# The node features staged in the second row block's score slots, two of their units split ahead of the exponentials, and the third adjacency slot loaded at once

## The chip, the cores and the metric

One core of one Trainium2 chip. The metric is device microseconds (us) of one execution; three executions of the kernel before gave a median of 934.59 us.

## The reference, cut to what matters

```python
# x (6144, 128) f32; adj (6144, 6144) int32, about one entry in 400 is 1
# v = L0_gnn_input (6144, 128) f32; w = L0_gnn_weight (128, 128) f32
h = jnp.maximum(layernorm(x), 0.0)
anchor_adj = jnp.einsum('md,de,ne->mn', h, w, v)
scores = jnp.where(adj > 0, anchor_adj, -2**32 + 1)
atten = softmax(scores / 0.07, axis=1)
out = x + atten @ v
```

## The kernel before, in words

The 6144 rows of x are cut into 48 row blocks r of 128 rows, two of them a pair j. The 6144 columns of a row block's scores are 6 units u of 1024 columns, a unit two tiles a of 512. The main loop is one counter G that every engine walks through in its own program: at step G, TensorE computes one 512-column half of the scores of row block G // 12, so a row block takes 12 steps. What belongs to (r, u, a) later is placed by fixed offsets from G, and engines meet only at semaphores. Each engine runs its instructions strictly in program order, and so does the queue of SyncE (SP), which issues every DMA.

**The stages of one unit.** TensorE multiplies in three float16 passes (L520 to L522). VectorE has turned the int32 adjacency unit in place into a mask (`make_mask`, L825), then adds it to the scores and writes them to a slot of `probs` (`add_mask`, L844), from which ScalarE makes exponentials in place (`exponent`, L669). Scores use two PSUM halves, so TensorE's scores of a unit wait for `masked_done` of the unit two before it. Half of the tiles are transposed on TensorE (L532), then split into a high and a low float16 part by ScalarE (`split_hi`, L651) and VectorE (`split_lo`, L865). The other half is split first (`plane_hi` on ScalarE, L661; `plane_lo` on GpSimd, L455) and transposed by DMA (`turn_planes`, L355). These are called tiles d0, d1, ... in the order of their splitting: the first six (d0 to d5) belong to row block 0, d6 to d12 to row block 1. `planes` has 6 buffers, so `plane_hi` of tile d waits for the DMA transpose of tile d-6. TensorE multiplies all transposed tiles with V (L557, L559).

**V.** `v_pair` holds V as a high and a low float16 part. Before the main loop the six units of V are loaded into `v_stage`, transposed on TensorE, multiplied with W into `ut_hi` and `ut_lo`, and their largest magnitudes give the scale `v_scale` (`scale_v`). Only then can V be split: for units 0 and 1 (`V_BY_POOL`) ScalarE scales in place and rounds (L703, L705) and GpSimd subtracts (`v_remainder`, L445, four pieces a unit); for units 2 to 5 ScalarE rounds (L707) and VectorE makes the low part (`v_last`, L872). `SPLIT_V` gives the steps: before, ScalarE splits units 0 to 5 at steps 13, 15, 17, 19, 23 and 27, each behind an exponential, and `v_last` runs one step later.

**Slots of the adjacency.** `adj_in` has three slots of one row block (3 MB). Before, slot 2 (`V_ADJ`) is `v_stage`. So row blocks 0 to 3 alternate between slots 0 and 1, and slot 2 is first loaded for row block 4. `load_adj(1)` is issued ahead of the loop; `load_adj(2)` waits until row block 0 is masked, `load_adj(3)` is at step 25 behind the masking of row block 1, `load_adj(4)` at step 30 (`STEPS + 6`) behind the last readers of `v_stage`, `load_adj(5)` at step 37 behind the masking of row block 2, and so on every 12 steps. In SP's program the DMA transposes lie between these loads by their own steps.

**Slots of the scores.** `probs` has 12 slots of one unit. Slots 0 to 5 hold V transposed (`vt`) before they take row block 0's scores; row block 1 takes slots 6 to 11.

Of the kernel before, what the change touches and what calls it, by code (L numbers as in the profile page):

```python
# [8 lines left out]
F32 = mybir.dt.float32  # L9
# [12 lines left out]
LOWEST = -3.0e38  # L22
# [7 lines left out]
ADJ_RING = 3  # L30
# [4 lines left out]
X_BLOCKS = 8  # L35
# [3 lines left out]
def gnn_attention(nc, x, adj, inp, weight, out):  # L39
# [13 lines left out]
    RB = M // P  # L53
    PAIRS = RB // 2
    UNITS = N // UNIT
    STEPS = 2 * N // BANK
    HALF = STEPS // 2
# [12 lines left out]
    Q_TURN = 12  # L70
    Q_SCALE = 13
    END = STEPS * (PAIRS - 1) + FINISH + 2
    SPLIT_V = {HALF + 1: 0, HALF + 3: 1, HALF + 5: 2, HALF + 7: 3, HALF + 11: 4, HALF + 15: 5}
    V_BY_POOL = 2
    LATE = (6, 4, 2)
    VT_SLOT = 0
    V_ADJ = 2
    U_RING = 4
    U_BY_POOL = HALF - 2
    W_STEPS = 1  # L80
# [58 lines left out]
    for G in range(1, STEPS * PAIRS, 2):  # L139
# [3 lines left out]
        r, u = G // HALF, (G % HALF) // 2  # L143
        slot[r, u], old[r, u] = free.pop(0)
        busy.append((HALF * r + TURN + late(r) + PER_UNIT * (u + 1), slot[r, u], (r, u)))

    adj_slot = {r: r % V_ADJ if r < 4 else (r + 1) % ADJ_RING for r in range(RB)}
    adj_count = {r: sum(1 <= i <= r and adj_slot[i] == adj_slot[r] for i in range(RB)) for r in range(RB)}  # L150
    adj_before = {r: max((i for i in range(r) if adj_slot[i] == adj_slot[r]), default=None) for r in range(RB)}

    with ExitStack() as ctx:  # L153
        def sb(name, shape, dt):
# [114 lines left out]


        vt = probs[:, VT_SLOT:VT_SLOT + UNITS, :].rearrange("p u n -> p (u n)")
        v_stage = adj_in[:, V_ADJ].rearrange("p u n -> p (u n)").bitcast(F32)


        u_stage = planes[:].rearrange("p s h c k -> p (s h c k)").bitcast(F32)
# [13 lines left out]
        def blocks_of(rows):  # L289

            return rows.rearrange("(t p b) n -> t b p n", p=P, b=X_BLOCKS)
# [21 lines left out]
        @block.sync  # L313
        def _(sp):
            def load_x(t):
                if t >= X_RING:
                    sp.wait_ge(out_ready, X_PAIRS * (t - X_RING + 1))
                sp.dma_start(x_in[:, t % X_RING], x.rearrange("(t p b) d -> t p b d", p=P, b=X_BLOCKS)[t]
                             ).then_inc(x_loaded, 16)

            def load_first_x():
                sp.dma_start(x_in[:, 0, :2], pairs_of(x)[0, 0]).then_inc(first_x_loaded, 16)

            def load_rest_of_first_x():
                sp.dma_start(x_in[:, 0, 2:], x.rearrange("(t p b) d -> t p b d", p=P, b=X_BLOCKS)[0, :, 2:]
                             ).then_inc(x_loaded, 16)

            def load_first_adj(u):

                sp.dma_start(adj_in[:, 0, u], blocks_of(adj)[0, 0, :, u * UNIT:(u + 1) * UNIT]  # L330
                             ).then_inc(first_adj_loaded[u], 16)

            def load_v(u):
                cu = UNIT // P
                sp.dma_start(v_stage[:, u * UNIT:(u + 1) * UNIT].rearrange("p (c d) -> p c d", d=D),
                             inp.rearrange("(c p) d -> p c d", p=P)[:, u * cu:(u + 1) * cu, :]
                             ).then_inc(v_loaded[u], 16)

            def load_adj(r):

                if adj_before[r] is not None:
                    sp.wait_ge(masked_done, UNITS * (adj_before[r] + 1))
                elif adj_slot[r] == V_ADJ:
                    sp.wait_ge(v_lo_done, V_BY_POOL)
                    sp.wait_ge(v_last_done, UNITS - V_BY_POOL)
                sp.dma_start(adj_in[:, adj_slot[r]].rearrange("p u n -> p (u n)"),
                             blocks_of(adj)[r // X_BLOCKS, r % X_BLOCKS]
                             ).then_inc(adj_loaded[adj_slot[r]], 16)

            def turn_planes(r, u, a):  # L350
                d = dma_tile[r, u, a]
                sp.wait_ge(plane_lo_done, d + 1)
                if d >= TURNED_RING:
                    sp.wait_ge(pv_done, place[dma_tiles[d - TURNED_RING]] + 1)
                sp.dma_start_transpose(planes_t[:, d % TURNED_RING].rearrange("p h c m -> p (h c) m"),  # L355
                                       planes[:, d % PLANE_RING].rearrange("p h c k -> p (h c k)")
                                       ).then_inc(planes_turned[d % TURNED_RING], 16)

            def store_out(j):
                sp.wait_ge(out_ready, j + 1)  # L360
                sp.dma_start(pairs_of(out)[j // X_PAIRS, j % X_PAIRS], out_sb[:]).then_inc(out_stored, 16)

            sp.dma_start(w_sb[:], weight).then_inc(w_loaded, 16)
            load_first_x()
            load_v(0)
            for u in range(1, UNITS):
                load_v(u)
                load_first_adj(u - 1)
            load_first_adj(UNITS - 1)
            load_rest_of_first_x()  # L370
            load_adj(1)
            for G in range(END):
                j, g = divmod(G, STEPS)
                for r in range(2, RB):
                    if G == (HALF * (adj_before[r] + 1) + 1 if adj_before[r] is not None else STEPS + 6):
                        load_adj(r)
                for r, u, a in tiles_at(G, split_step):
                    if crosses(r, u, a):
                        turn_planes(r, u, a)
                t, odd = divmod(j + 2, X_PAIRS)  # L380
                if g == 0 and odd == 0 and 1 <= t and X_PAIRS * t < PAIRS:
                    load_x(t)
                for jj in range(PAIRS):
                    if G == finish_step(jj) + 1:
                        store_out(jj)
            sp.wait_ge(out_stored, 16 * PAIRS)

        @block.gpsimd
        def _(pool):
# [71 lines left out]
            for h in range(U_BY_POOL):  # L461
                ut_remainder(h)
            normalise(1)
            for G in range(HALF, END):
                j, g = divmod(G, STEPS)
                if SPLIT_V.get(G, UNITS) < V_BY_POOL:
                    v_remainder(SPLIT_V[G])
                for r, u, a in tiles_at(G, split_step):
                    if crosses(r, u, a):
                        plane_lo(r, u, a)  # L470
                if j >= 1 and g == NORMALISE and j < PAIRS - 1:
                    normalise(j + 1)
                if g == Q_SCALE + 1 and j < PAIRS - 1:
                    split_h(j + 1)
# [159 lines left out]
        def _(act):  # L634
# [41 lines left out]
            def copy_vt(h):  # L676
                act.wait_ge(vt_ready, h + 1)
                nc.scalar.copy(vt[:, h * BANK:(h + 1) * BANK], ps_vt(h)).then_inc(vt_copied, 1)
# [34 lines left out]
            for h in range(HALF):  # L713
                split_ut(h)
                if h + 2 < HALF:
                    copy_vt(h + 2)
            for G in range(HALF, END):
                j, g = divmod(G, STEPS)
                for r, u, a in tiles_at(G, turn_step):
                    if not crosses(r, u, a):  # L720
                        split_hi(r, u, a)
                for r, u in at(G, EXP, PER_UNIT, UNITS):
                    exponent(r, u)
                if G in SPLIT_V:
                    split_v(SPLIT_V[G])
                for r, u, a in tiles_at(G, split_step):
                    if crosses(r, u, a):
                        plane_hi(r, u, a)
                if g == Q_SCALE and j + 1 < PAIRS:
                    scale_h(j + 1)  # L730

        @block.vector
        def _(dve):
# [84 lines left out]
            def make_mask(n):  # L818
                r, u = divmod(n, UNITS)
                if r == 0:  # L820
                    dve.wait_ge(first_adj_loaded[u], 16)
                else:
                    dve.wait_ge(adj_loaded[adj_slot[r]], 16 * adj_count[r])
                part = adj_in[:, adj_slot[r], u, :]
                nc.vector.tensor_scalar(part.bitcast(F32), part, 0.0, MASKED, ALU.is_le, ALU.mult  # L825
                                        ).then_inc(mask_ready, 1)

            def add_mask(r, u):
# [12 lines left out]
                        dve.wait_ge(plane_lo_done, crossed[-1] + 1)  # L841
                elif VT_SLOT <= slot[r, u] < VT_SLOT + UNITS:
                    dve.wait_ge(ut_ready, 2 * (slot[r, u] - VT_SLOT) + 2)
                nc.vector.tensor_tensor_reduce(  # L844
                    out=probs[:, slot[r, u], :], in0=ps_scores[:, n % 2, :],
                    in1=adj_in[:, adj_slot[r], u, :].bitcast(F32), scale=s_unscale[:, u:u + 1], scalar=LOWEST,
                    op0=ALU.add, op1=ALU.max, accum_out=unit_max[:, r % 2, u:u + 1]).then_inc(masked_done, 1)

            def row_max(r):
# [83 lines left out]
            for G in range(HALF, END):  # L933
# [7 lines left out]
                for r, u, a in tiles_at(G, turn_step):  # L941
                    if not crosses(r, u, a):
                        split_lo(r, u, a)
                if SPLIT_V.get(G - 1, 0) >= V_BY_POOL:
                    v_last(SPLIT_V[G - 1])
                if j < PAIRS and g % 2 == 1:
                    add_mask(G // HALF, (G % HALF) // 2)
# [24 lines left out]
```

## Time and profile before

| | |
|---|---|
| median of 3 runs | 934.59 us (931.26 to 937.0) |
| the profiled execution | 931.49 us, of which the profile's span is 929.7 us |
| TensorE busy | 907.4 us (98%), its granted clock 0.991 of full speed on average |
| VectorE, ScalarE, GpSimd busy | 863.6, 711.0, 617.6 us |
| HBM read | 157.35 MB; all DMA 261 GB/s on average |

The profile names engines PE (TensorE matmul), PEld (its weight loads), DVE (VectorE), ACT (ScalarE), POOL (GpSimd) and SP or SPq (SyncE's queue). L12 is line 12 of the kernel. Times in the rows are us from the span's start, unless marked ns. What stands behind an arrow in brackets is the idle time of the engine just before an instruction and what ended it.

### The profile page before, as it was taken

To read this page: it belongs to the slowest core of one execution; us is meant where nothing else is said; L and a number is where in the kernel's file an instruction comes from. 1 tells how busy PE (TensorE), PEld (TensorE's weight loads), DVE (VectorE), ACT (ScalarE), POOL (GpSimd) and SP (SyncE) were. 2 spreads that over 40 slices of the span, in tenths; PEclk is the share of its full clock that TensorE was granted. 3 is DMA by queue.
4 is the path that set the end of the run, shared out by engine and by line. 5 is a ranking of instruction groups with operands and counts; after the bars stand their busy time and mean duration, and the time that the engine had idled before them with its cause. 6 is when DMAs were issued, how large, how long until landed. Compare 5 with 4: busy or idle time off the path is not lost.

```text
span 929.7 us, 21339 instructions
## 1 busy us (share of the span) xinstructions
PE 907.4 (98%) x7563; PEld 671.0 (72%) x7563; DVE 863.6 (93%) x1614; ACT 711.0 (76%) x1244; POOL 617.6 (66%) x868
## 2 busy tenths in 40 slices
PE   8778999999999999999999999999999999999998
PEld 6345777777777777777777777777777777777777
DVE  6897799999999999999999999999999999999994
ACT  6776668778787787778777877877877788777776
POOL 4676557577676676665766866757757758667552
PEclk9978999999999999999999999999999999999999
DMA  9669999999999999999999999999999999999954
GB/s 310 259 189 274 296 256 249 283 273 265 264 263 320 256 238 288 290 266 251 320 270 252 286 310 267 258 304 257 258 292 288 251 257 292 278 250 253 240 100 77
DMA packets 344889, 242.90 MB, mean 261 GB/s; under 512 B 327760, under 2 KB 337232, under 8 KB 338768
## 3 DMA queue, kind: packets, MB, share of 16 engines
q1 hardware_dynamic: 344784, 241.55, 102.2%
q8 instruction: 60, 0.98, 0.4%
q14 instruction: 45, 0.37, 0.1%
HBM read 157.35 MB, written 3.15 MB: 173 GB/s over the span
## 4 chain that ended last, share of the span: by engine, by line
PE 89%; DMA 1%; ACT 1%; DVE 0%; issue 0%; DVEq 0%; ACTq 0%
PE ps_out L557 26%; PE ps_out L559 13%; PE ps_scores L520 12%; PE ps_scores L521 12%; PE ps_scores L522 12%; PE ps_pt L532 12%; DMA planes_t<-planes 1%; PE ps_out L487 1%; ACT pt_hi L651 0%; ACT probs L669 0%; DVE pt_lo L865 0%; DVE out_sb L894 0%; DVE out_sb L900 0%; DVEq L153 0%; ACT planes L661 0%
## 5 line engine op out<-in xcount | busy, mean ns | idle before, releaser
L455 POOL TENSOR_TENSOR planes<-probs,planes 128x256 f16<-128x256 f32 x618 | 489.9, 818 | 266.0 <-ACT planes L661 265.8
L844 DVE CUSTOM_DVE_ANT_0 probs<-ps_scores,adj_in,s_unscale 128x1024 f32<-128x1024 f32 x288 | 366.9, 1274 | 7.9 <-PE ps_scores L522 4.4
L669 ACT ACTIVATE probs<-probs,exp_bias 128x1024 f32<-128x1024 f32 x288 | 331.6, 1152 | 8.3 <-DVE exp_bias L859 7.7
L651 ACT CAST pt_hi<-ps_pt 128x512 f16<-128x512 f32 x267 | 156.1, 585 | 161.3 <-PE ps_pt L532 159.9
L825 DVE TENSOR_SCALAR adj_in<-adj_in 128x1024 f32<-128x1024 int32 x288 | 263.0, 913 | 0.0
L557 PE MATMUL ps_out<-v_pair,planes_t 128*128 128x256 f16 x1236 | 237.2, 273 | 0.0
L520 PE MATMUL ps_scores<-ut_hi,h_hi 128*128 128x512 f16 x576 | 220.1, 382 | 9.7 <-DVE unit_max L844 9.0
L559 PE MATMUL ps_out<-v_pair,planes_t 128*128 128x128 f16 x1236 | 220.8, 219 | 0.0
L521 PE MATMUL ps_scores<-ut_lo,h_hi 128*128 128x512 f16 x576 | 220.0, 382 | 0.0
L522 PE MATMUL ps_scores<-ut_hi,h_lo 128*128 128x512 f16 x576 | 219.7, 381 | 0.0
L865 DVE TENSOR_TENSOR pt_lo<-ps_pt,pt_hi 128x512 f16<-128x512 f32 x267 | 182.1, 683 | 36.2 <-ACT pt_hi L651 35.9
L661 ACT CAST planes<-probs 128x512 f16<-128x512 f32 x309 | 188.4, 617 | 32.9 <-DMA planes_t<-planes 24.9
L557 PE MATMUL ps_out<-v_pair,pt_hi 128*128 128x256 f16 x1068 | 205.0, 273 | 0.7 <-DVE pt_lo L865 0.5
L559 PE MATMUL ps_out<-v_pair,pt_lo 128*128 128x128 f16 x1068 | 190.9, 219 | 0.0
L532 PEld LDWEIGHTS ps_pt<-ident,probs 128*128 128x128 f32 x1068 | 133.5, 142 | 55.6 <-issue 6.5
L532 PE MATMUL ps_pt<-ident,probs 128*128 128x128 f32 x1068 | 161.6, 274 | 4.7 <-DVE pt_lo L865 4.7
L557 PEld LDWEIGHTS ps_out<-v_pair,planes_t 128*128 128x128 f16 x1236 | 121.2, 98 | 16.2
L557 PEld LDWEIGHTS ps_out<-v_pair,pt_hi 128*128 128x128 f16 x1068 | 104.8, 98 | 38.5 <-DVE pt_lo L865 1.2
L559 PEld LDWEIGHTS ps_out<-v_pair,planes_t 128*128 128x128 f16 x1236 | 121.2, 98 | 8.4
L559 PEld LDWEIGHTS ps_out<-v_pair,pt_lo 128*128 128x128 f16 x1068 | 104.7, 98 | 27.3 <-issue 0.5
L522 PEld LDWEIGHTS ps_scores<-ut_hi,h_lo 128*128 128x128 f16 x576 | 56.7, 98 | 69.1 <-issue 1.9
L520 PEld LDWEIGHTS ps_scores<-ut_hi,h_hi 128*128 128x128 f16 x576 | 56.6, 98 | 24.1 <-DVE unit_max L844 11.8
(74 smaller groups left out, 482.8 us busy)
## 6 DMA issues: line engine op xcount, KB each, us to landing
adj_in<-adj SPq DMA_DIRECT2D x47, 3072.0 KB, 11.2
planes_t<-planes SPq DMA_TRANSPOSE x309, 3.9
adj_in<-v SPq DMA_DIRECT2D x6, 512.0 KB, 7.5
adj_in<-adj SPq DMA_DIRECT2D x6, 512.0 KB, 8.4
y<-out_sb SPq DMA_DIRECT2D x24, 128.0 KB, 2.6
x_in<-x SPq DMA_DIRECT2D x5, 512.0 KB, 4.1
x_in<-x SPq DMA_DIRECT2D x1, 384.0 KB, 8.2
x_in<-x SPq DMA_DIRECT2D x1, 128.0 KB, 2.3
```

Source lines behind the costliest of these rows:

```text
L455: last = nc.gpsimd.tensor_tensor(planes[:, s, 1, c:c + 2], tile_of(r, u, a)[:, c:c + 2], planes[:, s, 0, c:c + 2], ALU.subtract)
L520: nc.tensor.matmul(dst, h_hi[:, j % 2, rows_of], ut_hi[:, cols], start=True, stop=False)
L521: nc.tensor.matmul(dst, h_hi[:, j % 2, rows_of], ut_lo[:, cols], start=False, stop=False)
L522: last = nc.tensor.matmul(dst, h_lo[:, j % 2, rows_of], ut_hi[:, cols], start=False, stop=True)
L532: last = nc.tensor.transpose(ps_pt[:, t % 2, c, :], tile_of(r, u, a)[:, c, :], ident[:])
L557: nc.tensor.matmul(acc, high[:, s, c, :], v_pair[:, ch].rearrange("p h d -> p (h d)"), start=(p == first_of[j] and c == 0), stop=False)
L559: last = nc.tensor.matmul(acc[:, :D], low[:, s, c, :], v_pair[:, ch, 0, :], start=False, stop=(p == last_of[j] and c == CH_TILE - 1))
L661: nc.scalar.copy(planes[:, d % PLANE_RING, 0], tile_of(r, u, a)).then_inc(plane_hi_done, 1)
L669: nc.scalar.activation(piece, piece, ACT.Exp, bias=exp_bias[:, r % 2:r % 2 + 1], scale=1.0, accum_out=unit_sum[:, r // 2 % 2, r % 2, u:u + ...
L825: nc.vector.tensor_scalar(part.bitcast(F32), part, 0.0, MASKED, ALU.is_le, ALU.mult).then_inc(mask_ready, 1)
L844: nc.vector.tensor_tensor_reduce(out=probs[:, slot[r, u], :], in0=ps_scores[:, n % 2, :], in1=adj_in[:, adj_slot[r], u, :].bitcast(F32), s ...
L865: nc.vector.tensor_tensor(pt_lo[:, t % PT_RING], ps_pt[:, t % 2], pt_hi[:, t % PT_RING], ALU.subtract).then_inc(pt_lo_done, 1)
```

## The change

V is loaded into the six `probs` slots that row block 1's scores take (`V_SLOT = 6`) and not into an adjacency slot. So `add_mask(1, u)` has to wait for the last reader of V's unit u. ScalarE splits V's units 0 and 1 ahead of the main loop, GpSimd makes their low parts there too, and the units 2 to 5 are split at steps 15, 17, 19 and 21. Row block r's adjacency goes to slot r % 3; the loads of row blocks 1 and 2 are issued at once, then row block 3's at step 13, 4's at step 25, 5's at step 37 and so on. The dictionaries `adj_slot`, `adj_count` and `adj_before` go.

```diff
-    SPLIT_V = {HALF + 1: 0, HALF + 3: 1, HALF + 5: 2, HALF + 7: 3, HALF + 11: 4, HALF + 15: 5}
+    SPLIT_V = {HALF + 3: 2, HALF + 5: 3, HALF + 7: 4, HALF + 9: 5}
-    V_ADJ = 2
+    V_SLOT = 6
-    adj_slot = {r: r % V_ADJ if r < 4 else (r + 1) % ADJ_RING for r in range(RB)}
...
-        v_stage = adj_in[:, V_ADJ].rearrange("p u n -> p (u n)").bitcast(F32)
+        v_stage = probs[:, V_SLOT:V_SLOT + UNITS, :].rearrange("p u n -> p (u n)")
...
             def load_adj(r):
-                if adj_before[r] is not None:
-                    sp.wait_ge(masked_done, UNITS * (adj_before[r] + 1))
-                elif adj_slot[r] == V_ADJ:
-                    sp.wait_ge(v_lo_done, V_BY_POOL)
-                    sp.wait_ge(v_last_done, UNITS - V_BY_POOL)
...
+                s = r % ADJ_RING
+                if r >= ADJ_RING:
+                    sp.wait_ge(masked_done, UNITS * (r - ADJ_RING + 1))
...
-            load_adj(1)
+            for r in range(1, ADJ_RING):
+                load_adj(r)
             for G in range(END):
                 j, g = divmod(G, STEPS)
-                for r in range(2, RB):
-                    if G == (HALF * (adj_before[r] + 1) + 1 if adj_before[r] is not None else STEPS + 6):
-                        load_adj(r)
+                r, odd = divmod(G - 1, HALF)
+                if odd == 0 and ADJ_RING <= r + ADJ_RING - 1 < RB:
+                    load_adj(r + ADJ_RING - 1)
...
             normalise(1)
+            for u in range(V_BY_POOL):
+                v_remainder(u)
             for G in range(HALF, END):
                 j, g = divmod(G, STEPS)
-                if SPLIT_V.get(G, UNITS) < V_BY_POOL:
-                    v_remainder(SPLIT_V[G])
...
                 if h + 2 < HALF:
                     copy_vt(h + 2)
+            for u in range(V_BY_POOL):
+                split_v(u)
             for G in range(HALF, END):
...
                 elif VT_SLOT <= slot[r, u] < VT_SLOT + UNITS:
                     dve.wait_ge(ut_ready, 2 * (slot[r, u] - VT_SLOT) + 2)
+                else:
+                    v = slot[r, u] - V_SLOT
+                    dve.wait_ge(vt_ready, 2 * v + 2)
+                    if v < V_BY_POOL:
+                        dve.wait_ge(v_lo_done, v + 1)
+                    else:
+                        dve.wait_ge(v_last_done, v - V_BY_POOL + 1)
...
-                if SPLIT_V.get(G - 1, 0) >= V_BY_POOL:
+                if G - 1 in SPLIT_V:
                     v_last(SPLIT_V[G - 1])
```

## Rows read from the trace of the kernel before

**Rows 1.** Busy time by stretches: stretch, length, each engine (instructions), clock, DMA share, GB/s.

```profile
40.00:60.00 20.00, 12.32 (x60) 5.92 (x58) 17.41 (x27) 18.44 (x30) 14.18 (x17) 0.83 0.53 166
60.00:80.00 20.00, 18.86 (x135) 12.70 (x136) 19.55 (x37) 14.76 (x28) 18.03 (x25) 0.91 0.95 308
80.00:100.00 20.00, 15.47 (x112) 11.20 (x110) 11.15 (x17) 8.84 (x18) 7.61 (x11) 0.83 1.09 278
...
140.00:180.00 40.00, 40.00 (x342) 29.76 (x340) 38.83 (x74) 31.49 (x55) 27.64 (x38) 1.00 1.07 263
```

**Rows 2.** TensorE's timeline, first matmul behind each gap: start, us, what, [idle before].

```profile
49.25 0.61 PE L520 MATMUL ps_scores<-ut_hi,h_hi 128*128 128x512 f16 x1 [4.76 <-DVE unit_max L844]
...
60.78 0.61 PE L520 MATMUL ps_scores<-ut_hi,h_hi 128*128 128x512 f16 x1 [2.03 <-DVE unit_max L844]
...
88.67 1.09 PE L532 MATMUL ps_pt<-ident,probs 128*128 128x128 f32 x4 [4.53 <-DVE pt_lo L865]
```

**Rows 3.** The chain that ended last, at 73 us: start, us, what.

```profile
73.23 13.39 DMA planes_t<-planes
```

**Rows 4.** SP's queue in order of time: start, us, what was issued.

```profile
57.55 0.58 SPq L346 DMA_DIRECT2D adj_in<-adj  x1
...
72.68 0.51 SPq L346 DMA_DIRECT2D adj_in<-adj  x1
73.23 14.26 SPq L355 DMA_TRANSPOSE planes_t<-planes  x4
87.53 0.57 SPq L346 DMA_DIRECT2D adj_in<-adj  x1
```

**Rows 5.** ScalarE's timeline, 31 to 41 us and at 86 us.

```profile
31.24 0.69 ACT L686 ACTIVATE ut_hi<-ps_out,u_scale 128x512 f16<-128x512 f32 x1 [0.82 <-PE ps_out L502]
36.86 1.15 ACT L669 ACTIVATE probs<-probs,exp_bias 128x1024 f32<-128x1024 f32 x1 [4.93 <-DVE exp_bias L859]
...
38.01 1.13 ACT L703 ACTIVATE adj_in<-adj_in,v_scale 128x1024 f32<-128x1024 f32 x1
39.18 1.05 ACT L705 CAST v_pair<-adj_in 128x1024 f16<-128x1024 f32 x1
...
86.69 0.62 ACT L661 CAST planes<-probs 128x512 f16<-128x512 f32 x1 [5.73 <-DMA planes_t<-planes]
```

**Rows 6.** Landing of the transposes issued at 50 to 125 us, and of the load issued at 16.72.

```profile
DMA to landing us min/median/max: 3.0/3.6/13.4
...
adj_in<-adj SPq DMA_DIRECT2D x1, 3072.0 KB, 15.1
```

**Rows 7.** Busy time in stretches of 2 us (columns as in rows 1).

```profile
60.00:62.00 2.00, 1.22 (x3) 0.51 (x4) 1.93 (x7) 0.74 (x2) 1.19 (x2) 0.65 0.98 393
...
94.00:96.00 2.00, 2.00 (x18) 1.49 (x16) 0.28 (x2) 0.65 (x2) 0.00 (x0) 0.81 1.09 393
```

**Rows 8.** GpSimd's timeline, 34 to 47 us, and line 445's durations (min/median/max, ns).

```profile
34.22 2.11 POOL L421 TENSOR_SCALAR h_norm<-x_in,moments,rstd 128x128 f32<-128x128 f32 x2
40.30 3.01 POOL L445 TENSOR_TENSOR v_pair<-adj_in,v_pair 128x256 f16<-128x256 f32 x4 [3.97 <-ACT v_pair L705]
...
44.35 2.56 POOL L445 TENSOR_TENSOR v_pair<-adj_in,v_pair 128x256 f16<-128x256 f32 x4
...
L445 POOL TENSOR_TENSOR v_pair<-adj_in,v_pair x8: 670/674/1122, 40.3 to 46.2; 128x256 f16<-128x256 f32 x8
```

**Rows 9.** VectorE's timeline, 37 to 66 us.

```profile
37.57 1.28 DVE L844 CUSTOM_DVE_ANT_0 probs<-ps_scores,adj_in,s_unscale 128x1024 f32<-128x1024 f32 x1
...
39.62 1.28 DVE L844 CUSTOM_DVE_ANT_0 probs<-ps_scores,adj_in,s_unscale 128x1024 f32<-128x1024 f32 x1
...
46.24 1.75 DVE L872 SCALAR_TENSOR_TENSOR v_pair<-adj_in,v_scale,v_pair 128x1024 f16<-128x1024 f32 x1 [2.37 <-ACT v_pair L707]
...
59.47 1.25 DVE L844 CUSTOM_DVE_ANT_0 probs<-ps_scores,adj_in,s_unscale 128x1024 f32<-128x1024 f32 x1
...
64.96 1.27 DVE L872 SCALAR_TENSOR_TENSOR v_pair<-adj_in,v_scale,v_pair 128x1024 f16<-128x1024 f32 x1
```

**Rows 10.** Waits of 120 to 880 us: who for whom, us in total, times, longest.

```profile
ACT planes L661 <- DMA planes_t<-planes: 19.2, 17, 3.1
```

More of the change, by code:

```diff
@@ L145, in gnn_attention @@
         busy.append((HALF * r + TURN + late(r) + PER_UNIT * (u + 1), slot[r, u], (r, u)))
-    adj_slot = {r: r % V_ADJ if r < 4 else (r + 1) % ADJ_RING for r in range(RB)}
-    adj_count = {r: sum(1 <= i <= r and adj_slot[i] == adj_slot[r] for i in range(RB)) for r in range(RB)}
-    adj_before = {r: max((i for i in range(r) if adj_slot[i] == adj_slot[r]), default=None) for r in range(RB)}
     with ExitStack() as ctx:
@@ L339, in load_adj @@
             def load_adj(r):
-                if adj_before[r] is not None:
-                    sp.wait_ge(masked_done, UNITS * (adj_before[r] + 1))
-                elif adj_slot[r] == V_ADJ:
-                    sp.wait_ge(v_lo_done, V_BY_POOL)
-                    sp.wait_ge(v_last_done, UNITS - V_BY_POOL)
-                sp.dma_start(adj_in[:, adj_slot[r]].rearrange("p u n -> p (u n)"),
-                             blocks_of(adj)[r // X_BLOCKS, r % X_BLOCKS]
-                             ).then_inc(adj_loaded[adj_slot[r]], 16)
+                s = r % ADJ_RING
+                if r >= ADJ_RING:
+                    sp.wait_ge(masked_done, UNITS * (r - ADJ_RING + 1))
+                sp.dma_start(adj_in[:, s].rearrange("p u n -> p (u n)"), blocks_of(adj)[r // X_BLOCKS, r % X_BLOCKS]
+                             ).then_inc(adj_loaded[s], 16)
             def turn_planes(r, u, a):
@@ L822, in make_mask @@
                 else:
-                    dve.wait_ge(adj_loaded[adj_slot[r]], 16 * adj_count[r])
-                part = adj_in[:, adj_slot[r], u, :]
+                    dve.wait_ge(adj_loaded[r % ADJ_RING], 16 * (r // ADJ_RING + (1 if r % ADJ_RING else 0)))
+                part = adj_in[:, r % ADJ_RING, u, :]
                 nc.vector.tensor_scalar(part.bitcast(F32), part, 0.0, MASKED, ALU.is_le, ALU.mult
@@ L843, in add_mask @@
                     dve.wait_ge(ut_ready, 2 * (slot[r, u] - VT_SLOT) + 2)
+                else:
[5 more added lines that the diff above has]
+                        dve.wait_ge(v_last_done, v - V_BY_POOL + 1)
                 nc.vector.tensor_tensor_reduce(
                     out=probs[:, slot[r, u], :], in0=ps_scores[:, n % 2, :],
-                    in1=adj_in[:, adj_slot[r], u, :].bitcast(F32), scale=s_unscale[:, u:u + 1], scalar=LOWEST,
+                    in1=adj_in[:, r % ADJ_RING, u, :].bitcast(F32), scale=s_unscale[:, u:u + 1], scalar=LOWEST,
                     op0=ALU.add, op1=ALU.max, accum_out=unit_max[:, r % 2, u:u + 1]).then_inc(masked_done, 1)
```

## The prediction

> **What bounds the kernel now.** First the table of busy times by stretches. From 100 us on TensorE has no idle time at all (40.00 of 40.00 us at clock 1.00 is the pattern up to 900 us), with VectorE close behind it at 38.83 of 40 [rows 1]. In that long part the change alters no instruction and no load's step, so its duration stays; only the moment at which TensorE enters it can move. What can be won lies ahead of 100 us: in 40 to 100 us TensorE is idle for 7.68, 1.14 and 4.53 us of the three stretches and its granted clock is 0.83 to 0.91 [rows 1].
>
> Next TensorE's timeline shows where these gaps are. Two of them end with an `add_mask` of VectorE (4.76 us before 49.25, 2.03 us before 60.78), one with `split_lo` (4.53 us before 88.67) [rows 2]. Now the chain of waits for the last: it goes back over `split_hi` and a `plane_hi` to one DMA transpose, issued at 73.23 and landed 13.39 us later [rows 3]; ScalarE stood still 5.73 us for it at 86.69 [rows 5]. Such a transpose lands in 3.6 us in the median [rows 6]. SP's queue gives the reason: the 3 MB load of row block 4 was issued at 72.68, directly ahead of it [rows 4]. This load is there because slot 2 had been V's: three loads (57.55, 72.68, 87.53) fall into 30 us, where the steady part has one load for each row block, 19 us (an estimate: 800 us from 100 to 900 over some 42 row blocks).
>
> **Part 1, the load of row block 4.** It leaves step 30. After the change the loads are: 1 and 2 at once, 3 at step 13 (where 2 is issued now, at about 36.8 us), 4 at step 25 (where 3 is now, 57.55), 5 at step 37 in both. So no load is left between 57.55 and step 37. The transposes d7 to d10, which now go out from 73.23 to 87.49 behind the load, need about 1.3 us of issue each and some 3.6 us to land [rows 4, 6]. Tile d7 then lands at about 77, and `plane_hi` of d13, which TensorE's gap hangs on and which ScalarE reaches at about 81 (86.69 less 5.73), doesn't wait [rows 5]. Gone with it:
> the gap, from 83.98 (where the matmuls stop) to 88.67, 4.7 us; and the half clock behind it. The clock is 1.2 GHz up to about 94.76 (the 2 us of 94 to 96 have a mean of 0.81, so 0.76 us of them at half) [rows 7], so 6.1 us are spent on 3.05 us of work: 3.05 us. Sum: 7.75 us.
>
> What becomes late next: load 5. It still waits for row block 2's masking (75.5 us) and for d10's issue, and now comes at about 78 instead of 87.53. Tiles d11 and d12 lie behind it: with the worst landing of rows 6 d11 lands at 79.2 + 13.4 = 92.6, and the `plane_hi` that needs its buffer (d17, step 47) would come at about 91 to 92. A wait of 1 to 2 us; the steady part has 17 of these, up to 3.1 us, with TensorE never idle [rows 10, 1]. I cost it at nothing; without that cover it would be 1 to 2 us.
>
> **Part 2, V's first two units.** ScalarE makes four instructions, 2 x (1.13 + 1.05) = 4.36 us, out of the loop into the time ahead of it. It is free from 31.93 to 36.86 [rows 5], 4.93 us, and `v_scale` is there at 31.0: cost nothing, hidden by the wait for the first row maximum with 0.5 us to spare. GpSimd's eight pieces move behind `normalise(1)`, which ends at 36.33, and take 3.01 + 2.56 us [rows 8]: ready at 39.3 and 41.9. GpSimd was idle there until 40.30, so nothing of its own is late.
>
> **Part 3, the new waits of `add_mask(1, u)`.** Units 0 and 1 want these pieces. They ran at 37.57 and 39.62 [rows 9]; now at 39.3 and 41.9, so VectorE is 2.3 us late. Behind it in VectorE's order are the masks, and TensorE waits for its `masked_done`. For units 2 to 5 VectorE itself made the low part a step earlier, and ScalarE, rid of four instructions, has rounded them in time (unit 2 at about 41): no wait. So the 2.37 us in which VectorE now waits for ScalarE before 46.24 [rows 9] are gone. But all four `v_last` now precede `add_mask(2, 0)`, where three did: one more, 1.27 to 1.75 us [rows 9]. Sum at the end of `add_mask(2, 0)`, now 60.72: + 2.3 - 2.4 + 1.3 to 1.75 - 0 to 1.3 (each `v_last` that no longer runs beside GpSimd takes 1.27 in place of 1.75, and masks gain likewise), so between 0.1 us earlier and 1.7 later; I take 0.5 later. After it the last `v_last` (64.96, 1.27 us) is missing, which puts VectorE 0.8 us ahead.
>
> What TensorE gets: its scores of step 26 come later than now, so that the 2.03 us gap before 60.78 shrinks to about 1 us. Now it runs at half clock from 60.78 to 64.1 (0.65 and then 0.50 of full speed), 1.65 us lost [rows 7]. From step 32 on it follows VectorE, 0.7 to 1.8 us ahead of now. I take 1.0 us of gain. Bounds: at the long piece of 1.122 us [rows 8] for all eight pieces, unit 1 is ready at 45.3, 3.4 us later, and the gain becomes a loss of 2.8 us; with the light ends of all terms and the full clock kept, a gain of 2.4.
>
> A `v_last` beside GpSimd took 1.75 us and one without a V piece beside it 1.27 [rows 9]. The Trainium skill, page "SBUF — State Buffer", section "SBUF: two separate sides", says that VectorE (with two SBUF inputs or in a two-port mode) and GpSimd take a shared port pair for a whole instruction while the other blocks. By that rule, which these rows agree with, two or three VectorE instructions under the eight pieces would each wait up to a piece of 0.67 us, and the result would be 0.7 us worse than by the rows.
>
> **Part 4, the third slot at once.** Load 2 is issued at about 17.2 behind load 1, which landed 15.1 us after 16.72, at 31.8 [rows 6], and is first needed at 36.74. Kept in order, it costs nothing. If both shared the rate evenly, load 1 would land some 7.4 us later (3 MB at what it now takes behind the small loads), at 39.2, and as VectorE now waits until 39.3 for V anyway, only one mask of 0.7 us shows. I take nothing. The queue is free again well before the first transpose at 50.7.
>
> **The sum.** 7.75 + 1.0 = 8.75 us off the profiled execution's 931.49 us: 922.7. The median of the runs shown is 3.1 us above that execution; taken off the median, 925.8 us, 0.9% faster. I predict 925.8.
>
> **The rivals.**
> (a) V's hand-over costs: VectorE waits for GpSimd at the long pieces, loss 2.8 us instead of the gain of 1.0. For: VectorE and GpSimd do slow each other. Against: seven of eight pieces took 0.67. 934.6 - 7.75 + 2.8 = 929.6.
> (b) The start gains all it can: 7.75 + 2.4 = 10.2, so 924.4, with runs like the fastest shown some 3 us less. For: ScalarE has time to spare and TensorE's idle time is cut into pieces of under 2 us.
> (c) The stall is GpSimd's, whose pieces for d5 to d10 run without a pause from 68 to 77 us. Then d7 would be late without load 4 too, and only the start gains: 933.6. Against: d7 was issued at 73.23 and landed late, it wasn't split late [rows 3].
> (d) The other side: load 5 comes 9 us earlier, and the transposes behind it, without the pause that the stall gave, hold up `plane_hi` again. It decides when a transpose behind a load lands over 3.1 us after its buffer is wanted [rows 10] and keeps on doing so. Once: 7.75 us given back, 933.5. At the loads 5, 6 and 7: 925.8 + 3 x 7.75 = 949, slower. Against: the steady part has the same order of loads and transposes, and no gap.
> (e) The two loads share, 0.7 us: inside the forecast's range.
>
> **Chances.** Forecast 0.46 (by itself 922 to 929), (a) 0.16, (b) 0.18, (c) 0.08, (d) once 0.08, repeated 0.04. The range leaves out (c) and (d), 0.20: low is (b) with runs at the level of the fastest, 931.3 - 11 = 920; high is (a) with 1.4 us of scatter, 931. About 1% is what a measurement of this kernel can tell from no change; 1% faster is 925.2. (b) mostly and nearly half of the forecast lie below it: faster 0.40. Slower is (d) repeated, 0.04. The rest, 0.56, is within 1%.
>
> **What would show it.** The profile after should have: no load issued between about 57 and 77 us, transposes d7 to d10 landing in 3 to 4 us, no TensorE gap at 80 to 90 and clock 1.00 there; from 60 to 100 us TensorE busy almost throughout; `add_mask(1, 0)` at about 39.3 behind an idle of 1.5 us ended by GpSimd's line for V; no wait of VectorE for ScalarE in `v_last`; ScalarE's first exponential still at 36.9; the end of TensorE's steady part 8 to 9 us earlier with the same 19 us per row block. The prediction is wrong if a gap of over 2 us turns up at 88 to 96 behind load 5, if load 1 lands after 37, or if the clock stays at half for longer stretches between 40 and 65 than the 4.5 and 3.3 us that TensorE now works at it.

## The result and the profile after

| | before | after |
|---|---|---|
| median of the runs | 932.09 us (9 runs, 931.26 to 937.0) | 925.95 us (9 runs, 923.63 to 927.59) |
| profiled execution | 931.49 us, span 929.7 | 925.24 us, span 923.4 |
| TensorE busy, mean clock | 907.4 us, 0.991 | 903.6 us, 0.998 |

The ratio of after to before is 0.9913 (95% interval 0.9891 to 0.9934): 8.1 us less at 932. The two medians by themselves lie only 6.1 us apart (0.9934, the upper edge of that interval); runs of the kernel before scatter by 6 us, those of the one after by 4.

The table by stretches of the kernel after (stretch, length, busy time and instructions of TensorE, weight loads, VectorE, ScalarE, GpSimd, then clock, DMA share, GB/s) stands against [rows 1]:

```profile
40.00:60.00 20.00, 11.66 (x55) 5.33 (x56) 18.39 (x28) 12.92 (x21) 7.75 (x11) 0.91 0.59 181
60.00:80.00 20.00, 18.94 (x148) 12.61 (x146) 19.55 (x40) 17.21 (x34) 17.75 (x27) 1.00 0.94 233
80.00:100.00 20.00, 20.00 (x180) 15.52 (x179) 17.80 (x35) 14.75 (x28) 11.87 (x15) 1.00 1.09 271
...
140.00:180.00 40.00, 40.00 (x345) 29.96 (x343) 38.86 (x74) 31.53 (x56) 28.67 (x43) 1.00 1.04 286
```

From 80 to 100 us TensorE now never stands still, at full clock, where it was idle for 4.53 us. From 40 to 60 us it is idle more than before (8.34 against 7.68 us), and yet it is 0.30 us ahead at 75 us, as the marker below shows.

TensorE's timeline has the gaps of [rows 2] no more; in their place, from 40 to 70 us:

```profile
41.49 0.39 PE L512 MATMUL ps_scores<-ut_hi,h_hi 128*128 128x512 f16 x1 [2.06 <-DVE unit_max L845]
...
50.99 0.39 PE L512 MATMUL ps_scores<-ut_hi,h_hi 128*128 128x512 f16 x1 [1.80 <-DVE unit_max L845]
...
58.56 0.39 PE L512 MATMUL ps_scores<-ut_hi,h_hi 128*128 128x512 f16 x1 [1.67 <-DVE unit_max L845]
...
61.86 0.39 PE L512 MATMUL ps_scores<-ut_hi,h_hi 128*128 128x512 f16 x1 [0.42 <-DVE unit_max L845]
```

One gap of 4.76 us has become several of 1.4 to 2.1 us, and the one before 60.78 shrank from 2.03 to 0.42 us.

SP's queue, against [rows 4]:

```profile
58.53 0.34 SPq L338 DMA_DIRECT2D adj_in<-adj  x1
62.07 17.28 SPq L346 DMA_TRANSPOSE planes_t<-planes  x8
79.41 0.57 SPq L338 DMA_DIRECT2D adj_in<-adj  x1
```

No load lies between 59 and 79 us. The eight transposes issued in between landed in 7.6 us at most; d7 to d10 among them took 3.2 to 4.8 us (forecast: 3 to 4).

The best marker of progress is the transpose of h, which TensorE does once in 24 steps (one pair of row blocks): among others at steps 36 and 60, and for the last time at step 540. Of the kernel before:

```profile
75.92 0.39 PE L487 MATMUL ps_out<-ident,h_norm 128*128 128x128 f32 x2
...
122.86 0.39 PE L487 MATMUL ps_out<-ident,h_norm 128*128 128x128 f32 x2
...
851.91 0.39 PE L487 MATMUL ps_out<-ident,h_norm 128*128 128x128 f32 x2
```

Of the kernel after:

```profile
75.62 0.39 PE L479 MATMUL ps_out<-ident,h_norm 128*128 128x128 f32 x2
...
114.89 0.39 PE L479 MATMUL ps_out<-ident,h_norm 128*128 128x128 f32 x2
...
845.66 0.39 PE L479 MATMUL ps_out<-ident,h_norm 128*128 128x128 f32 x2
```

The lead is 0.30 us at step 36, 7.97 us at step 60 and 6.25 us at the last one. So the stretch with the stall gave 7.67 us, the start 0.30, and 1.72 us were lost again in the steady part, where the instructions are the same. Both of the smaller numbers need an explanation. In this profile TensorE stands still after 100 us at 558 and at 703, behind a ScalarE wait of 3.48 and 3.70 us for a DMA transpose. At the start, the kernel after was 0.67 us late already at step 12 (the first such transpose at 37.05 against 36.38), before any new wait; it comes from the warm-up matmuls, six of which took 1.63 us in place of 0.91. Taken from step 12 to step 36, the kernel after needs 38.57 us and the one before 39.54: 0.97 us less.

The stretch of steps 36 to 60 is the steadiest number of the case: in all nine profiles below and above that have the adjacency loads of this stretch where the kernel after has them, it takes 39.26 or 39.27 us, against 46.94 before.

### The profile page after: what moved, and what is told of

Read it like the earlier page. It is cut to its first block, busy times and chain, and to the rows that moved or that the text cites. A ratio compares the mean times of both kernels' runs of the same rounds, so it can differ in the third digit from the quotient of the medians.

```text
span 923.4 us, 21344 instructions
## 1 busy us (share of the span) xinstructions
PE 903.6 (98%) x7563; PEld 668.8 (72%) x7563; DVE 855.8 (93%) x1614; ACT 708.5 (77%) x1244; POOL 605.3 (66%) x868
## 4 chain that ended last, share of the span: by engine, by line
PE 87%; DMA 3%; DVE 1%; ACT 1%; issue 0%; SPq 0%; POOL 0%; DVEq 0%; ACTq 0%
PE ps_out L549 26%; PE ps_out L551 13%; PE ps_scores L512 12%; PE ps_scores L513 12%; PE ps_scores L514 12%; PE ps_pt L524 12%; DMA planes_t<-planes 3%; PE ps_out L479 1%; DVE probs L845 0%; ACT probs L661 0%; ACT pt_hi L643 0%; SPq L346 0%; DVE pt_lo L866 0%; DVE adj_in L819 0%; POOL planes L447 0%
## 5 line engine op out<-in xcount | busy, mean ns | idle before, releaser
L447 POOL TENSOR_TENSOR planes<-probs,planes 128x256 f16<-128x256 f32 x618 | 481.4, 804 | 275.3 <-ACT planes L653 275.3
L819 DVE TENSOR_SCALAR adj_in<-adj_in 128x1024 f32<-128x1024 int32 x288 | 258.5, 898 | 0.0
L653 ACT CAST planes<-probs 128x512 f16<-128x512 f32 x309 | 188.3, 617 | 43.4 <-DMA planes_t<-planes 35.8
L549 PEld LDWEIGHTS ps_out<-v_pair,pt_hi 128*128 128x128 f16 x1068 | 104.5, 98 | 39.5 <-DVE pt_lo L866 2.4
## 6 DMA issues: line engine op xcount, KB each, us to landing
adj_in<-adj SPq DMA_DIRECT2D x47, 3072.0 KB, 11.1
```

The lines of the kernel that those rows point to most:

```text
L447: last = nc.gpsimd.tensor_tensor(planes[:, s, 1, c:c + 2], tile_of(r, u, a)[:, c:c + 2], planes[:, s, 0, c:c + 2], ALU.subtract)
L549: nc.tensor.matmul(acc, high[:, s, c, :], v_pair[:, ch].rearrange("p h d -> p (h d)"), start=(p == first_of[j] and c == 0), stop=False)
L653: nc.scalar.copy(planes[:, d % PLANE_RING, 0], tile_of(r, u, a)).then_inc(plane_hi_done, 1)
```

## The experiments

Theory: the 3 MB load of row block 4 ahead of the tiles d7 to d10 made the stall, and moving it away is the whole gain but 1 us. Rivals: GpSimd's backlog, or V's late split, made it; or any way of keeping the load from those transposes would do.

**The load put back.**

```diff
+                if odd == 0 and ADJ_RING <= r + ADJ_RING - 1 < RB and r != 2:
                     load_adj(r + ADJ_RING - 1)
+                if G == STEPS + 6:
+                    load_adj(4)
```

> The changed kernel, with row block 4's load put back to step 30, nothing else. Theory (the load ahead of tiles d7 to d10 in SP's queue makes the stall): the TensorE gap of about 4.5 us and the half clock behind it come back at 80 to 90 us, + 7.7 us, 933.5 against the 926 of the changed kernel. Rival (GpSimd's backlog or V's late split makes it): 926.

934.67 us, ratio to before 1.0008 (0.9983 to 1.0032): the whole gain is gone. SP's queue and TensorE's timeline of this kernel, its gap and the transposes of h at steps 36 and 60:

```profile
72.24 0.58 SPq L338 DMA_DIRECT2D adj_in<-adj  x1
72.86 13.41 SPq L346 DMA_TRANSPOSE planes_t<-planes  x4
```
```profile
86.71 0.63 PE L526 MATMUL ps_pt<-ident,probs 128*128 128x128 f32 x4 [3.57 <-DVE pt_lo L868]
```
```profile
74.91 0.39 PE L481 MATMUL ps_out<-ident,h_norm 128*128 128x128 f32 x2
...
119.61 0.39 PE L481 MATMUL ps_out<-ident,h_norm 128*128 128x128 f32 x2
```

The gap is back behind the load. Steps 36 to 60 take 44.70 us, 5.4 more than in the kernel after (39.27) and not the 7.7 expected: the gap is 3.57 us and the half clock behind it, from 88 to 91 us, costs some 1.7. The next 24 steps add 1.4 us (a gap of 1.1 us at 121). V's new place and split, kept here, are worth little by themselves: TensorE is at step 36 at 74.91 us, 1.0 us earlier than before, with the same start (36.34 against 36.38). At step 60 it is 3.25 us ahead of before; but it has lost all of that and more by the last transpose (855.67 against 851.91), to eleven gaps of 0.1 to 0.8 us, 4.5 us together, and a little more at each restart. So the load put back gives back 6.9 us by step 84; that the whole run is as slow as before takes the later gaps too, and whether the load has a part in those isn't shown.

**Six small loads in the kernel before.**

```diff
+    UNIT_LOADS = [STEPS + 6, STEPS + 7, STEPS + 8, STEPS + 9, STEPS + 10, STEPS + 11]
+                if G in UNIT_LOADS:
+                    load_unit(4, UNIT_LOADS.index(G))
```

> The kernel before, V still in the third adjacency slot, but row block 4's load cut into six loads of 0.5 MB at steps 30 to 35, each between two transposes. Theory (it is 3 MB in one piece ahead of the transposes that hurts): each transpose is late by at most one or two units of 1.4 us, the gap at 84 us goes, - 7.7 us, 924.5 without V having moved. Rival (the load must be out of this stretch altogether): time between 928 and 932, a gap of 2 to 4 us remains.

935.49 us, ratio 1.0019 (0.9998 to 1.0041). Half of the theory came true and the time did not follow. Stretches (columns as above):

```profile
80.00:100.00 20.00, 20.00 (x177) 15.10 (x174) 14.14 (x25) 10.74 (x21) 7.59 (x11) 1.00 1.12 333
100.00:120.00 20.00, 16.87 (x141) 12.09 (x140) 14.46 (x29) 11.89 (x23) 13.95 (x22) 1.00 1.05 272
```

The stall at 84 us is gone and TensorE is 4.4 us ahead at step 60 (118.46). Then it stands still at 101 to 105 and at 122 us, behind the loads of row blocks 5 and 6, and at step 84 it is where the kernel before is:

```profile
159.91 0.39 PE L498 MATMUL ps_out<-ident,h_norm 128*128 128x128 f32 x2
```
```profile
159.93 0.39 PE L487 MATMUL ps_out<-ident,h_norm 128*128 128x128 f32 x2
```

So three loads in 30 us are a debt of the queue. Cut up, the third load costs the same, only 20 to 40 us later: steps 36 to 84 take 83.97 us here, 84.01 before and 76.33 after.

**More buffers in the kernel before**, so that `plane_hi` waits for the transpose seven tiles back.

```diff
-PLANE_RING = 6
+PLANE_RING = 7
-PT_RING = 4
+PT_RING = 3
```

> The kernel before with the same rings, 7 and 3. Theory (the stall at 84 us is ScalarE waiting for the buffer of the tile d7, queued behind row block 4's load): with 7 buffers d13 needs d6, which landed before the load, and d14 needs d7 at about 84, so the TensorE gap shrinks from 4.5 us to 0 to 1 and the clock stays up; but load 5 follows behind, so part may come back at 95 to 125. 925 to 930. Rival (the debt of the queue comes back in full behind load 5, as with the load cut in units): 933.

934.65 us, ratio 0.9989 (0.9964 to 1.0014). The gap of 4.53 us at 84 us shrinks to 0.81, as the reading of the chain had it, but gaps at 122 us and at nine later places, from 273 to 753 us, take the gain: `h` is transposed at 116.21 (6.7 us ahead) and at 855.01 (3.1 behind). The rival's time was right, its reason only in part. Behind load 5 the stretch of steps 60 to 84 is 2.1 us longer than before, and the kernel is still 4.5 us ahead there (155.42 against 159.93). The rest goes at places where other variants, with load 4 moved, also stop at times, so it is not shown to be the debt of this load.

**The seven buffers in the kernel after.** Edit as above.

> The changed kernel, with 7 in place of 6 buffers for the tiles that the DMA transposes (the space is from the ring of tiles transposed on TensorE, 3 in place of 4). Theory (the steady part's gaps come from ScalarE waiting for the transpose six tiles back, landed late behind an adjacency load): ScalarE's wait for these DMAs in 100 to 895 us falls from 36 to 58 us to under 10, TensorE has no gap there, 923.5 and a scatter of under 2 us. Rival (the gaps come from elsewhere, or the ring of 3 makes new ones): 926 or more.

927.91 us, ratio 0.9916 (0.9888 to 0.9945), runs from 922.91 to 930.94. The profile did what the theory said, a span of 921.1 us, not one TensorE gap from 100 to 895 us; waits of ScalarE there (who for whom, us in total, times, longest), first the kernel after, then with seven buffers:

```profile
ACT planes L653 <- DMA planes_t<-planes: 35.8, 27, 3.7
```
```profile
ACT planes L653 <- DMA planes_t<-planes: 2.9, 5, 1.0
```

But the scatter of the runs stays, so one buffer is not the cure, and one clean profile is not the median. (The ring of the other tiles went from 4 to 3 buffers in the same edit; the two weren't tried apart.)

**x loaded elsewhere.**

```diff
-                if g == 0 and odd == 0 and 1 <= t and X_PAIRS * t < PAIRS:
+                if g == 6 and odd == 0 and 1 <= t and X_PAIRS * t < PAIRS:
```

> The changed kernel, with the five loads of x in the loop moved from step 0 to step 6 of their pair, so that they don't stand directly ahead of an adjacency load. Theory A (the gaps late in the steady part come from an x load of 0.5 MB directly ahead of the 3 MB load): no TensorE gap after 100 us, 924 in place of 926, less scatter. Rival B (the gaps have nothing to do with x): 926 and gaps as before.

926.97 us, ratio 0.9924 (0.9894 to 0.9954), with gaps at eight steps of the steady part from 302 to 856 us. I had this theory from the two gaps at 558 and 703, behind two x loads; it is wrong.

**The kernel after, twice more.**

> The changed kernel once more, nothing altered. Its first profile was 8.0 us ahead of before at 123 us, but only 6.3 us ahead at the end: TensorE stood still for 0.4 to 0.9 us at 558 and at 703, behind a ScalarE wait of 3.5 and 3.7 us for a DMA transpose. Theory A (these waits come and go from execution to execution, because transposes behind an x load and an adjacency load land at the edge of when they are wanted): another profile has them at other places or not at all, and the span is 921.5 to 926. Rival B (the change puts them at fixed places): gaps at 558 and 703 again. Also: the first 0.7 us of delay, seen at 8 us in the first profile behind a clock that rose later, should be gone or different (theory) or the same (if V's new place in SBUF makes it).

> The changed kernel unaltered, as the measure for the others of this chip: ratio 0.991 to before, 8 us, and a profile whose steady gaps lie elsewhere than in the first two.

925.76 us, ratio 0.9916 (0.9885 to 0.9947), and 927.58 us, ratio 0.9913 (0.9891 to 0.9934). The first has its steady gaps at 375 and 740 us, the second at 302, 339, 375, 450, 705 and 742: which of the places has a gap changes from execution to execution. The places themselves are not random. In every profile with six buffers and whole loads, each gap from 124 to 895 us comes 4 to 7 us behind a transpose of h, so at the same steps of a pair; and each wait of ScalarE of over 3 us there stands behind the same one of the pair's two adjacency loads, the one issued 9 to 13 us ahead of the transpose of h. Why that load and not the other wasn't tried. At step 12 the three executions stand at 37.05, 36.76 and 36.04 us: the start scatters by 1 us.

**Each load in two halves**, six steps apart.

```diff
+                units = slice(part * UNITS // 2, (part + 1) * UNITS // 2)
+                cols = slice(part * N // 2, (part + 1) * N // 2)
...
+                for part in range(2):
+                    r, odd = divmod(G - 1 - part * HALF // 2, HALF)
```

> The changed kernel, with every 3 MB load of an adjacency row block cut into two of 1.5 MB, six steps apart. Theory (what makes the steady gaps is the length of one load in front of the transposes, up to 13.7 us to landing): the longest landing falls to 8 or 9 us, ScalarE's waits fall to under 10 us in total, 923.5. Rival (the queue as a whole is short of time, so pieces only spread the lateness): 926 or more, gaps as before.

979.65 us, ratio 1.0465 (1.0428 to 1.0502), 44 us slower than before. Not one byte more is moved. The queue line (packets, MB, share of 16 engines) of the kernel after, then of this one, with its line of transposes from the DMA issues (median us to landing) and ScalarE's wait from 100 to 895 us:

```profile
q1 hardware_dynamic: 344784, 241.55, 102.2%
```
```profile
q1 hardware_dynamic: 351552, 241.55, 105.0%
...
planes_t<-planes SPq DMA_TRANSPOSE x309, 7.1
...
ACT planes L658 <- DMA planes_t<-planes: 180.4, 87, 5.0
```

The packets take 105.0% of a span that is itself 54 us longer, a transpose lands in 7.1 us in place of 3.9, and ScalarE waits for transposes 87 times. So in this mix of loads and transposes the 47 additional DMAs cost about 1.2 us of time each (an estimate: 54.4 us of span over 47). Half a load doesn't land in half the time: the median is 7.7 us for 1.5 MB and 11.1 us for 3 MB in the kernel after, so transposes now queue behind two pieces of 7.7 us. Whether it is the change from one kind of DMA to the other or the smaller pieces wasn't tried apart.

**Half the bytes.** The adjacency of row blocks 6 to 47 is loaded for its first 3072 columns only; the other columns' masks are made from what lies in the slot, so this kernel leaves out half of those rows' adjacency. Every other instruction stays.

```diff
+                units, cols = (UNITS, N) if r < 6 else (UNITS // 2, N // 2)
+                sp.dma_start(adj_in[:, s, :units].rearrange("p u n -> p (u n)"),
+                             blocks_of(adj)[r // X_BLOCKS, r % X_BLOCKS][:, :cols]
```

> The changed kernel, with the adjacency loads of row blocks 6 to 47 cut to their first half (1.5 MB, no second piece; the masks of the other columns are made from what lies in the slot, so the output isn't the reference's). Every other instruction stays. Theory (the scatter of 4 us and the gaps in the steady part come from the DMA queue being nearly full, the seven-buffer kernel's scatter too): no TensorE gap after 100 us, all runs within 1.5 us of each other, median 922 to 924. Rival (scatter comes from the clock at the start or from elsewhere): the scatter stays at 4 us or more.

922.46 us, and all four runs within 922.18 to 922.85. Its queue line, ScalarE's wait from 100 to 895 us, and its last transpose of h:

```profile
q1 hardware_dynamic: 344784, 175.49, 86.0%
```
```profile
ACT planes L655 <- DMA planes_t<-planes: 0.2, 1, 0.2
```
```profile
843.07 0.39 PE L481 MATMUL ps_out<-ident,h_norm 128*128 128x128 f32 x2
```

With half the bytes there is neither gap nor, in these four runs, scatter, so the 3.3 to 5.1 us between 922.5 and the medians of the kernel after (925.8 to 927.6), and its scatter, come from the adjacency loads. Two readings of that are left: the queue as a whole has too little room, or each single load of 3 MB lies too long ahead of the transposes (a load of 1.5 MB landed in 7.5 us in the median here, a transpose in 3.5). This edit changes both at once. The loads in halves kept the bytes, but added DMAs, so they don't part the two either.

**Load 2 held back.**

```diff
-            for r in range(1, ADJ_RING):
-                load_adj(r)
+            load_adj(1)
...
+                if G == HALF + 1:
+                    sp.wait_ge(masked_done, UNITS)
+                    load_adj(2)
```

> The changed kernel, with row block 2's load held back until row block 0 is masked (step 13), directly ahead of row block 3's. Theory A (what counts is that load 4 no longer falls ahead of tiles d7 to d10; the queue is idle from 47 to 58 us anyhow): the two loads end at about 59, load 4 goes out at 59 as now, same time, 926. Rival B (the gain needs the idle time of the queue at 30 to 40 us): the first transposes d0 to d2 and load 4 come 5 to 10 us late, and 2 to 4 us are lost.

924.36 us, ratio 0.9886 (0.9858 to 0.9913), beside 0.9913 (0.9891 to 0.9934) for the kernel after on the same chip: nothing is lost. Load 4 went out at 57.66. That load 2 is issued at once is not what gives the gain. Here it landed at 53.8 us, before load 4 went out; how late it may come wasn't tried.

**V by VectorE.**

```diff
-    V_BY_POOL = 2
+    V_BY_POOL = 0
-    SPLIT_V = {HALF + 3: 2, HALF + 5: 3, HALF + 7: 4, HALF + 9: 5}
+    SPLIT_V = {HALF + 1: 1, HALF + 3: 2, HALF + 5: 3, HALF + 7: 4, HALF + 9: 5}
```

> The changed kernel, with V's units 0 and 1 given to VectorE as well: GpSimd makes no low part of V, ScalarE makes one instruction a unit in place of two. Theory (VectorE's wait for GpSimd at the start is worth at most what VectorE then does in it): the idle time of 1.96 and 0.70 us in front of the first two additions goes, two more instructions of 1.27 us come in; the transpose of h at about 75 us comes 0 to 0.7 us earlier, the time is 925.5, same as the changed kernel. Rival (the wait for V costs TensorE 2 us or more at the start): 923.

Step 36 at 74.50 us, 0.4 us before the load put back with the same start (74.91); 927.27 us, ratio 0.9918 (0.9893 to 0.9942), the same as the kernel after. So the wait for GpSimd costs TensorE 0.4 us by step 36, which the time of the whole can't show. Together with seven buffers:

> The changed kernel with seven buffers for the tiles that the DMA transposes (and three for those of TensorE) and V's units 0 and 1 made by VectorE. Theory: the 0.4 us at the start of the one and the missing steady gaps of the other add up; profile 920.7 us of span, median 1 to 2 us under the changed kernel's on the same chip. Rival: no difference from the changed kernel that can be measured.

927.54 us, ratio 0.9899 (0.9871 to 0.9926), against 927.58 of the kernel after on that chip: no difference. The profile misses the 920.7 us expected by far: its span is 928.4 us, with gaps at nine places from 305 to 749 us, where seven buffers alone had none. So the clean profile of the seven buffers was, as far as these two show, a good execution and no property of that kernel.

## Why the prediction was right, point by point

**Part 1, predicted 7.75 us, measured 7.67** between steps 36 and 60 (46.94 us before, 39.27 after). The gap and the half clock behind it were priced from rows at both levels. (The gap of 4.7 us counts from 83.98, where the next matmul would have started; the profile's 4.53 counts from 84.14, where the last one ended. So each stop costs some 0.16 us more than the idle time in brackets.) Nothing took their place there: load 5 came at 79.41 (predicted 78), and TensorE was busy 20.00 of 20.00 us behind it. That the load is the cause is shown by putting it back; rival (c) falls, as GpSimd has the same work there without the load and no stall comes of it.

**Parts 2 and 3, predicted 1.0 us, measured 1.0.** In the profile it is 0.30, and 0.97 when the start's 0.67 is taken off; the load put back has 1.0 at an equal start, and every other profile with V split in this way needs 38.6 us from step 12 to step 36, where the kernel before needs 39.54. How the 1.0 was reached in the prediction is weaker than the hit: the sum left 0.1 us earlier to 1.7 later for VectorE, and both the 0.5 and the 1.0 were choices within such bounds. The terms, from ScalarE's, VectorE's and GpSimd's timelines, each with the 0.67 in it:

```profile
37.53 1.15 ACT L661 ACTIVATE probs<-probs,exp_bias 128x1024 f32<-128x1024 f32 x1 [0.68 <-DVE exp_bias L860]
```
```profile
36.97 5.96 POOL L437 TENSOR_TENSOR v_pair<-probs,v_pair 128x256 f16<-128x256 f32 x8
```
```profile
40.14 1.28 DVE L845 CUSTOM_DVE_ANT_0 probs<-ps_scores,adj_in,s_unscale 128x1024 f32<-128x1024 f32 x1 [1.96 <-POOL v_pair L437]
...
43.10 1.28 DVE L845 CUSTOM_DVE_ANT_0 probs<-ps_scores,adj_in,s_unscale 128x1024 f32<-128x1024 f32 x1 [0.70 <-POOL v_pair L437]
...
44.91 1.28 DVE L873 SCALAR_TENSOR_TENSOR v_pair<-probs,v_scale,v_pair 128x1024 f16<-128x1024 f32 x1
...
55.32 1.72 DVE L873 SCALAR_TENSOR_TENSOR v_pair<-probs,v_scale,v_pair 128x1024 f16<-128x1024 f32 x1
...
60.55 1.25 DVE L845 CUSTOM_DVE_ANT_0 probs<-ps_scores,adj_in,s_unscale 128x1024 f32<-128x1024 f32 x1
```

ScalarE's four instructions are hidden and its first exponential waits on as before, with 0.68 us to spare. GpSimd took 5.96 us for the eight pieces (sum of rows: 5.57), since two of them were long ones of 1.12 us in place of one, so the two additions came at 39.5 and 42.4 (predicted 39.3 and 41.9). No `v_last` waits for ScalarE, and of four three took 1.28 us. Beside the pieces VectorE had only two masks, which took 0.77 and 1.05 us in place of 0.69, and no `v_last`; the 0.7 us by which the prediction's second reckoning made the result worse did not show. `add_mask(2, 0)` ended 0.4 us later than before (predicted 0.5). TensorE's gap in front of step 28 is 0.42 us, smaller than the 1 us I expected, and its clock stays at 2.4 GHz from about 45 us on. It fell once, at about 42 us behind the gap of 2.06 us, where VectorE is the bound, so that it cost nothing.

**Part 4, predicted nothing.** Load 2, issued behind load 1, landed 22.8 us after its issue and load 1 some 16.0 us after its own, where it took 15.1 alone. Shared evenly, load 1 would have been 7.4 us later; it was 0.9, so the two went nearly in order.

**What was wrong: "In that long part the change alters no instruction and no load's step, so its duration stays".** The instructions are the same and the duration is not. From step 60 to the last transpose of h the profiles measure 729.05 us (before), 730.77, 730.07 and 733.30 (after, three executions), 736.06 (load put back), 737.30 (six small loads), and 728.84 with half the bytes. The reading behind it was the 40.00 of 40.00 us of TensorE, which shows what waits today, not how near the DMA queue is to making it wait. [Rows 10] showed 17 waits of up to 3.1 us; I took these as harmless cover. They are, but with nothing to spare: with six buffers, from 124 us on, ScalarE waits of up to 2.9 us stay hidden, one of 2.94 makes a gap of 0.15 and one of 3.13 a gap of 0.34, which is about where rival (d) put the point. (At 111 us one of 3.40 still stayed hidden.) The kernel after waits more there: 35.8 us in 27 waits, against 19.2 in 17. The loss against before is 1.0 to 4.3 us in its three profiles. The kernel before seems to lose as much in most of its executions (medians of 932.1 to 936.3 against a profile of 931.49 without a gap from 100 to 895 us), and then it hardly touches the difference; but of that kernel only this one execution was profiled, so whether the change makes the gaps more frequent is open.

One of the prediction's signs failed with it: the last transpose of h was to come 8 to 9 us earlier and came 6.25 (7.2 and 4.7 in the other two profiles). The best check of the 8.75 us is a pair of profiles without such gaps and with equal starts (36.38 and 36.39 us at step 12), the kernel before and the one with half the bytes: 851.91 and 843.07, 8.84 us. The profile of the kernel after with seven buffers, also without gaps, gives 8.61, with a start 0.23 us later. A smaller slip: a row block takes 18.2 us (36.41 for two) and not 19.

The forecast of 925.8 us met 925.95 us, on sums of 8.75 predicted and 8.1 measured by the ratio. That it met it to 0.2 us is luck. It was taken off a median of 934.59 us from three runs; nine runs gave 932.09, from which the same sum would have led to 923.3. What was right is the mechanism, and the ratio: 0.9906 forecast, 0.9913 measured.

## What to carry to other kernels

If a prefetch has to be late because its slot is lent to something else, ask what it lands in front of in the queue: here one 3 MB load at the wrong place cost 4.7 us of stall and 3 us of half clock, and lending another buffer removed both. Look at the whole debt of the queue and not at the wait alone: cutting the load removed the wait at 84 us and brought it back in full 20 to 40 us later; adding a buffer brought back 2 us of it there, and still no gain could be measured. And where the engine that bounds the kernel is busy all the time, cut the bytes of a suspected second bound in half once; if the scatter goes, it comes from those transfers. And put profiles side by side by a marker that recurs: stretches of 24 steps repeat to 0.01 us here, where whole runs of one kernel differ by several us.

## What was not expected of the hardware

Cutting the 47 adjacency loads into halves, with the same bytes, costs 54 us of span. In the kernels with the queue's packets at 101.6 to 103.2% of the span, runs scatter by 3 to 10 us; at 86.0%, with loads of half the size, by 0.7 us. And the first 10 us scatter: the same six warm-up matmuls took 0.91 or 1.63 us, which moves everything behind them by up to 0.7 us, although the clock column shows 1.00 in both.
